# A recommender's embedding gathers and pair products: all 26 tables gathered into two buffers, pair products on VectorE

## The diff under test

All 26 tables are gathered, into two buffers that the groups use by turns. The row ids of all groups are made at the start, and the group loop is unrolled. The sums, the 27 vectors and the pair products stay with one sample to a partition: for each pair of tables VectorE multiplies the new two vectors with all vectors in front of them (a tensor-tensor with both inputs in SBUF, broadcast) and reduces over the 64 numbers, which gives the features of the top network; TensorE turns the 512 features in four blocks of 128. The dense layers run on up to 512 samples, and ScalarE does their ReLU. The one-hot path is gone.

```diff
         @block.gpsimd
...
+            pool.wait_ge(ids_ready, 1)
+            for g in range(groups):
+                if g == 1:
+                    pool.wait_ge(ids_ready, 2 if full == groups else 3)
+                for k in range(pairs):
+                    if g >= 2:
+                        pool.wait_ge(summed, pairs * (g - 2) + k + 1)
+                    for t in range(2 * k, 2 * k + 2):
                         for l in range(lookups):
                             pool.indirect_dma_start(
-                                out=fetched[:, k, t % 2, l, :], out_offset=None, in_=emb_rows,
-                                in_offset=bass.IndirectOffsetOnAxis(ap=row_ids[:, t, l:l + 1], axis=0),
-                            ).then_inc(gathered[k], 16)
...
-            with pool.Fori(1, groups):
-                pool.wait_ge(ids_ready, due_a)
-                pool.reg_add(due_b, due_a, 1)
-                gather(range(0, ids_a))
-                pool.wait_ge(ids_ready, due_b)
-                pool.reg_add(due_a, due_b, 1)
-                gather(range(ids_a, pairs))
+                                out=fetched[0:count[g], g % 2, t, l, :], out_offset=None, in_=emb_rows,
+                                in_offset=bass.IndirectOffsetOnAxis(ap=row_ids[0:count[g], g, t, l:l + 1], axis=0),
+                            ).then_inc(gathered[g % 2][k], 16)
...
         @block.vector
...
-            def make_onehot(n):
-                for k in range(batch):
-                    c = n * batch + k
-                    last = dve.tensor_scalar(onehot[:, n % ring * batch + k, :],
-                                             index_ps[0:chunk_rows, :, :].rearrange("p l b -> p (l b)"),
-                                             row_of[:, c:c + 1], None, ALU.is_equal)
-                last.then_inc(onehot_made, 1)
...
+            def make_ids(n, first, end):
+                dve.tensor_tensor(row_ids[0:n, first:end, :, :].rearrange("p g t l -> p g (t l)"),
+                                  raw_idx[0:n, first:end, :],
+                                  table_base[0:n, :].unsqueeze(1).to_broadcast([n, end - first, per_sample]),
+                                  ALU.add).then_inc(ids_ready, 1)
...
+            def sum_lookups(g, k):
+                dve.wait_ge(gathered[g % 2][k], 16 * 2 * lookups * (g // 2 + 1))
+                dve.tensor_reduce(vectors_of(g, 2 * k + 1, 2 * k + 3),
+                                  fetched[0:count[g], g % 2, 2 * k:2 * k + 2, :, :].rearrange("p t l d -> p t d l"),
+                                  AX.X, ALU.add).then_inc(summed, 1)
+
+            def multiply(g, k):
+                n = 2 * k + 2
+                shape = [count[g], 2, n, dim]
+                if k == 0:
+                    dve.wait_ge(x_ready, g + 1)
+                dve.wait_ge(summed, pairs * g + k + 1)
+                dve.tensor_tensor(products[0:count[g], k % 2, 0:2 * n * dim].rearrange("p (t i d) -> p t i d", t=2, d=dim),
+                                  vectors_of(g, 0, n).unsqueeze(1).to_broadcast(shape),
+                                  vectors_of(g, n - 1, n + 1).unsqueeze(2).to_broadcast(shape),
+                                  ALU.mult).then_inc(multiplied, 1)
+
+            def reduce_products(g, k):
+                n = 2 * k + 2
+                if k == 0 and g >= 2:
+                    dve.wait_ge(transposed, 2 * (g - 1))
+                dve.wait_ge(multiplied, pairs * g + k + 1)
+                dve.tensor_reduce(vec[0:count[g], g % 2, feature_start(k):feature_start(k) + 2 * n],
+                                  products[0:count[g], k % 2, 0:2 * n * dim].rearrange("p (i d) -> p i d", d=dim),
+                                  AX.X, ALU.add).then_inc(zreduced, 1)
+
+            for g in range(groups):
+                for k in range(pairs):
+                    sum_lookups(g, k)
+                    multiply(g, k)
+                    reduce_products(g, k)
...
         @block.tensor
...
+            def transposes(g):
+                if g > 0:
+                    pe.wait_ge(turned_made, 2 * g)
+                pe.wait_ge(zreduced, pairs * g + pairs - 2)
+                for c in range(1, chunks):
+                    last = pe.transpose(turn_ps[:, c, 0:count[g]], vec[0:count[g], g % 2, c * P:(c + 1) * P],
+                                        identity[0:count[g], 0:count[g]])
+                last.then_inc(transposed, 1)
+                pe.wait_ge(x_ready, min(g + 2, groups))
+                pe.wait_ge(zreduced, pairs * g + pairs)
+                pe.transpose(late_ps[:, dim:dim + count[g]], vec[0:count[g], g % 2, 0:P],
+                             identity[0:count[g], 0:count[g]]).then_inc(transposed, 1)
...
+            for g in range(groups):
+                transposes(g)
+                if g + 2 < groups:
+                    make_x(g + 2)
+                if g == spans[span_of[g]][-1]:
+                    top(span_of[g])
```

More of the change, by code:

```diff
@@ L13, with feature_start, dlrm_kernel @@
 P = 128
[L14 to L33, removed]
+LANES = 128
+FEATURES = 512
+X_AT = 448
+ONE_AT = 447
+def feature_start(pair):
+    if pair == 12:
+        return 0
+    if pair == 11:
+        return 52
+    return 128 + sum(4 * (k + 1) for k in range(pair + 1, 11))
+def dlrm_kernel(nc, dense, sparse_idx, emb, bw0, bb0, bw1, bb1, bw2, bb2, tw0, tw1, tb1, tw2, tb2, out):
+    dense_in, samples = dense.shape
+    _, tables, lookups = sparse_idx.shape
@@ L34, in dlrm_kernel @@
     rows_per_table = emb.shape[1]
     dim = emb.shape[2]
-    assert lanes == P and groups * lanes == samples
     vectors = tables + 1
-    assert 2 * dim == P and vectors <= Q
+    pairs = tables // 2
+    assert pairs == 13 and tables == 2 * pairs and 2 * dim == P
+    assert X_AT + dim == FEATURES and feature_start(0) + 4 <= ONE_AT
     h1, h2 = bw0.shape[1], bw1.shape[2]
-    t1, t2 = tw0x.shape[1], tw1.shape[2]
+    t1, t2 = tw0.shape[2], tw1.shape[2]
     kb1, kb2, kt1, kt2 = h1 // P, h2 // P, t1 // P, t2 // P
@@ L42, in dlrm_kernel @@
     assert kb1 == kt1 == 4 and kb2 == kt2 == 2
[L43 to L66, removed]
+    chunks = FEATURES // P
+    groups = -(-samples // LANES)
+    count = [min(LANES, samples - g * LANES) for g in range(groups)]
+    full = samples // LANES
+    spans = [range(b, min(b + 4, groups - 1)) for b in range(0, groups - 1, 4)] + [range(groups - 1, groups)]
@@ L68, in dlrm_kernel, with columns, width @@
+    span_of = {g: b for b, span in enumerate(spans) for g in span}
+    def columns(span):
+        return slice(span[0] * LANES, span[0] * LANES + sum(count[g] for g in span))
+    def width(span):
+        return sum(count[g] for g in span)
+    widest = max(width(span) for span in spans)
+    per_sample = tables * lookups
     emb_rows = emb.rearrange("t r d -> (t r) d")
-    kept_rows = emb[kept].rearrange("(p c) d -> p c d", c=chunks)
-    idx_by_lane = sparse_idx.rearrange("(p g) t l -> p (g t l)", g=groups)
@@ L71, in dlrm_kernel @@
-    per_group = tables * lookups
+    idx_flat = sparse_idx.rearrange("b t l -> b (t l)")
     with ExitStack() as ctx:
@@ L81, in sem @@
             return ctx.enter_context(nc.semaphore(name))
-        raw_idx = sb("raw_idx", [P, groups * per_group], I32)
-        row_ids = sb("row_ids", [P, tables, lookups], I32)
+        raw_idx = sb("raw_idx", [P, groups, per_sample], I32)
+        row_ids = sb("row_ids", [P, groups, tables, lookups], I32)
         base_int = sb("base_int", [P, tables, lookups], I32)
-        table_base = sb("table_base", [P, tables, lookups])
-        fetched = sb("fetched", [P, pairs, 2, lookups, dim])
-        sums = sb("sums", [P, pairs, 2, dim])
+        table_base = sb("table_base", [P, per_sample])
+        fetched = sb("fetched", [P, 2, tables, lookups, dim])
+        vec = sb("vec", [P, 2, FEATURES + tables * dim])
+        products = sb("products", [P, 2, 2 * tables * dim])
         identity = sb("identity", [P, P])
[L90 to L106, removed]
+        ones = sb("ones", [1, P])
+        dense_sb = sb("dense_sb", [dense_in + 1, samples])
         bw0_sb = sb("bw0_sb", [dense_in + 1, h1])
@@ L119, in dlrm_kernel @@
         tb2_sb = sb("tb2_sb", [1, 1])
[L120 to L132, removed]
+        turned = sb("turned", [P, 2, chunks, widest])
+        th1 = sb("th1", [P, kt1, widest])
+        th2 = sb("th2", [P, kt2, widest])
+        y = sb("y", [1, samples])
+        first_ps = ps("first_ps", [P, 4, 512])
+        second_ps = ps("second_ps", [P, 2, 512])
+        turn_ps = ps("turn_ps", [P, chunks, P])
+        late_ps = ps("late_ps", [P, 512])
         idx_first = sem("idx_first")
@@ L138, in dlrm_kernel @@
         base_made = sem("base_made")
-        rows_made = sem("rows_made")
         identity_made = sem("identity_made")
         consts_set = sem("consts_set")
+        pads_set = sem("pads_set")
         ids_ready = sem("ids_ready")
[L143 to L146, removed]
```

(181 more changed lines are left out.)

315 lines of the change are left out of this document (43 added, 272 removed).

## What the kernel has to compute

```python
x = dense_x                                   # (2048, 13)
for W, b in bot:                              # 13 -> 512 -> 256 -> 64
    x = relu(x @ W.T + b)
E = vmap(lambda tab, ix: tab[ix].sum(axis=1), in_axes=(0, 1), out_axes=1)(emb_tables, sparse_idx)
Tcat = concatenate([x[:, None, :], E], axis=1)         # (2048, 27, 64)
Z = einsum('bim,bjm->bij', Tcat, Tcat)
li, lj = tril_indices(27, k=-1)
h = concatenate([x, Z[:, li, lj]], axis=1)             # (2048, 415)
for i, (W, b) in enumerate(top):              # 415 -> 512 -> 256 -> 1
    h = h @ W.T + b
    h = sigmoid(h) if i == last else relu(h)
```

## The kernel as it stood

| | before |
|---|---|
| time, median of 3 runs | 2048.4 us (2048.15 to 2050.54) |
| span of the profiled execution, which is also its time | 3460.0 us |
| busy: PE, PEld, DVE | 1859.0, 909.1, 1521.3 us |
| busy: ACT, POOL | 360.4, 1524.1 us |
| gathers (L228, POOL DMA_INDIRECT) | 1604, 1522.3 us, 949 ns each |
| waits of POOL in front of gathers | 1833.0 us, of which for row ids (L327) 1353.7 |
| sums of four rows (L353, DVE) | 208, 200.1 us |
| one-hot matrices (L341, DVE) | 1500, 1006.6 us |
| mean granted TensorE clock | 0.655 |

### One profiled run, no edit

How to read it: one execution, slowest core, us unless ns; L and a number is a source line. 1 busy time by engine, 2 the same in 40 slices (tenths; PEclk the granted TensorE clock), 3 DMA queues, 4 the chain that set the end, 5 groups by cost and what they waited for, 6 DMA issues and landing times.

```text
span 3460.0 us, 20138 instructions
## 1 busy us (share of the span) xinstructions
PE 1859.0 (54%) x6326; PEld 909.1 (26%) x6326; DVE 1521.3 (44%) x3043; ACT 360.4 (10%) x1242; POOL 1524.1 (44%) x1614
## 2 busy tenths in 40 slices
PE   1544737537465373654746548455484553844537
PEld 0113213132141321313313123131231312413127
DVE  2533527336263362633715337154372542724424
ACT  1001001010010100101001010010100101001013
POOL 7564451544515435164351642526425264252640
PEclk7665757657576575665856658567585675855756
DMA  4110010100101001010010100101001010010100
GB/s 106 19 22 15 15 20 5 20 16 14 20 3 21 17 13 20 5 21 17 11 20 6 21 17 10 21 7 21 17 9 20 8 21 17 8 20 9 21 18 1
DMA packets 53387, 60.23 MB, mean 17 GB/s; under 512 B 26467, under 2 KB 26595, under 8 KB 53222
## 3 DMA queue, kind: packets, MB, share of 16 engines
q0 software_dynamic: 51328, 52.66, 8.1%
q1 hardware_dynamic: 1470, 6.56, 0.6%
q10 hardware_dynamic: 566, 0.73, 0.1%
HBM read 59.83 MB, written 0.01 MB: 17 GB/s over the span
## 4 chain that ended last, share of the span: by engine, by line
issue 35%; PE 29%; another core or an unknown queue 20%; DVE 13%; ACT 1%; DMA 0%; DVEq 0%; SPq 0%
PE low_ps L520 9%; PE high_mid_ps L520 8%; DVE onehot L341 6%; PE first_ps L567 4%; DVE z L401 4%; PE z_ps L552 3%; DVE sums L353 2%; PE rest_ps L496 1%; PE pair_ps L536 1%; PE first_ps L564 1%; PE first_ps L488 1%; ACT vec L282 1%; PE index_ps L508 0%; ACT z L292 0%
## 5 line engine op out<-in xcount | busy, mean ns | idle before, releaser
L228 POOL DMA_INDIRECT fetched<-in_emb,row_ids x1604 | 1522.3, 949 | 1833.0 <-DVE row_ids L327 1353.7
L341 DVE TENSOR_SCALAR onehot<-index_ps,row_of 125x512 bf16<-125x512 f32 x1500 | 1006.6, 742 | 921.8 <-remote 507.9
L520 PE MATMUL high_mid_ps<-onehot,high_mid 125*128 125x512 bf16 x1500 | 664.1, 443 | 349.3 <-issue 347.0
L520 PE MATMUL low_ps<-onehot,low 125*64 125x512 bf16 x1500 | 681.5, 454 | 306.1 <-issue 302.8
L552 PE MATMUL z_ps<-vec 64*128 64x112 f32 (+2 forms) x1088 | 260.0, 423 | 662.3 <-issue 266.5
L401 DVE COPY z<-z_ps 32x28 f32<-32x28 f32 (+2 forms) x1088 | 222.1, 204 | 872.5 <-remote 562.0
L552 PEld LDWEIGHTS z_ps<-vec 64*128 64x128 f32 x1088 | 237.1, 321 | 700.4 <-ACT z L292 404.2
L520 PEld LDWEIGHTS low_ps<-onehot,low 125*64 125x64 bf16 x1500 | 167.1, 111 | 756.1 <-issue 756.1
L520 PEld LDWEIGHTS high_mid_ps<-onehot,high_mid 125*128 125x128 bf16 x1500 | 147.4, 98 | 749.0 <-issue 747.4
L292 ACT ACTIVATE z<-z_ps 32x28 f32<-32x28 f32 (+2 forms) x1088 | 223.9, 206 | 733.6 <-remote 562.1
L279 ACT ACTIVATE vec<-pair_ps 64x512 f32<-64x512 f32 x64 | 55.5, 866 | 2050.6 <-PE pair_ps L536 1072.7
(11 more groups left out here) (44 smaller groups left out, 315.7 us busy)
## 6 DMA issues: line engine op xcount, KB each, us to landing
fetched<-in_emb,row_ids POOLq DMA_INDIRECT x1604
raw_piece<-in_emb SPq DMA_DIRECT2D x4, 781.2 KB
tw0z_sb<-in_tw0z SPq DMA_DIRECT2D x1, 1792.0 KB
raw_idx<-in_sparse_idx SPq DMA_DIRECT2D x1, 780.0 KB, 5.9
bw_sb<-in_bw ACTq DMA_DIRECT2D x1, 512.0 KB
tw_sb<-in_tw SPq DMA_DIRECT2D x1, 512.0 KB
tw0x_sb<-in_tw0x SPq DMA_DIRECT2D x1, 128.0 KB
dense_sb<-in_dense ACTq DMA_DIRECT2D x1, 104.0 KB
```

Source lines behind the costliest of these rows:

```text
L228: pool.indirect_dma_start(out=fetched[:, k, t % 2, l, :], out_offset=None, in_=emb_rows, in_offset=bass.IndirectOffsetOnAxis(ap=row_ids[:, ...
L341: last = dve.tensor_scalar(onehot[:, n % ring * batch + k, :], index_ps[0:chunk_rows, :, :].rearrange("p l b -> p (l b)"), row_of[:, c:c + ...
L520: last = pe.matmul(rows, w, onehot[:, slot * batch + k, :], start=(opens and k == 0), stop=(closes and k == batch - 1))
```

## Timing with the edit

Change in run time: +18.9%.

| | before | after |
|---|---|---|
| time, median of 4 runs each | 2048.29 us (2048.15 to 2050.54) | 2435.78 us (2435.12 to 2438.15) |
| ratio after to before | | 1.1892, 95% interval 1.1875 to 1.1909 |
| span of the profiled execution | 3460.0 us | 2436.3 us |
| busy: PE, DVE, POOL | 1859.0, 1521.3, 1524.1 us | 213.1, 1057.3, 1905.1 us |
| gathers | 1604, 949 ns each | 1664, 1144 ns each |

The account below looks back on a forecast made before the run. GpSimd's unbroken stream of row gathers was taken to bound the kernel. 1664 x 1.248 us and a 24 us tail give 2105 us; 296 us of gathers held by pair products make 2400 us, range 2290 to 2490.

Parts of the forecast that it names:

- an unbroken stream of gathers: GpSimd's row gathers in the old kernel's timed runs: 1604 at 1.248 us make 2002 of 2048 us.
- 9 us of held gathers: Old kernel: about 9 us lost where gathers take 2.65 and 1.87 us instead of 0.94.
- about 33 us of work behind the last pair: End of the old kernel: some 33 us of work behind the last pair of tables, within the 2048 us sum.
- The work taken from TensorE and VectorE would give nothing: Removing the one-hot work from TensorE and VectorE takes away work that is off the path.
- Gathers alone would give 2105 us: New kernel's GpSimd: 60 gathers added, 1664 x 1.248 = 2077 us, with a tail of about 24 us, 2105 us.
- A gather waits for a tensor-tensor with two SBUF inputs but not for a reduction: A gather beginning during such a VectorE instruction waits for its end, 2.65 and 1.87 us instead of 0.94; reductions do no harm.
- The size, 296 us: New pair products on VectorE delay gathers by about 18.5 us a group, 296 us in 16 groups.
- half a period: Pair products: each delays one gather by its length less the time until that gather, taken as half a gather's period.
- VectorE was put at 85 us a group: VectorE's whole work in the new kernel, about 85 us a group, keeps pace with the gathers.
- The rival: Old kernel hung on VectorE and TensorE, 0.30 us issue is profile-only; new takes 1664 x 0.95 plus 320, 1900 us; faster 0.04.

## Afterwards

### Why the prediction was right

The prediction was 2400 us in a range of 2290 to 2490, slower with a chance of 0.95; measured were 2435.8 us, slower by 18.9%. The main cause: VectorE's pair products, multiplies with both inputs in SBUF, hold up GpSimd's gathers, which set the time of the kernel, and cost 333 us. With one of the two inputs read from PSUM and all else kept, the kernel took 2106.3 us; with that input copied to another place in SBUF, it took 2402.6 us.

- The kernel before was bound by an unbroken stream of gathers, 1.248 us each, though its profiled run shows GpSimd waiting for row ids for 1354 us. This was right. It was read from the sum alone: 4 us ahead of the first gather, 1604 x 1.248, 9 us of held gathers and about 33 us of work behind the last pair make 2048 us, the measured time, with no room for other waits. The 33 us stand in no row of the stretched profile; in three variants of the old kernel with unstretched profiles 31 to 32 us passed from the start of the last gather to the end, which leaves the sum within 2 us. 60 gathers more in the old kernel, with only the sums and row ids that belong to them, took it to 1.035 times its time (2125.1 beside 2052.9 us), and 128 fewer took it to 1891.6 us.
- The work taken from TensorE and VectorE would give nothing. Right: their busy time fell by 1646 and 464 us, and none of it showed.
- Gathers alone would give 2105 us, 1664 x 1.248 and a tail of 24 us. Right: the version in which the products hold none, with one input in PSUM, took 2106.3 us, and from the start of the last gather to the end the changed kernel took 2436.3 - 2413.3 = 23 us.
- A gather waits for a tensor-tensor with two SBUF inputs but not for a reduction. Right; it was read from long gathers of the old kernel, eight among 1604 (2.65 and 1.87 us where others take 0.94). The Trainium skill, page "SBUF — State Buffer", section "Who interferes with whom", says that a VectorE instruction with two SBUF inputs contends with a GpSimd instruction that reads SBUF. The runs agree for the gather, whose row ids lie there: 3.14 us beside a multiply with both inputs in SBUF, 0.94 us with one in PSUM.
- The size, 296 us, was the one term that was off; it measured 333, and the 37 us between them are the miss of the forecast. The length of the multiplies was right (26.5 us a group forecast, 421.2 / 16 = 26.3 measured). What failed was the step that took the time from a multiply's start to the next gather as half a period, 0.62 us. It is no chance value: VectorE is set off by a gather's landing, so the multiplies begin at much the same lead before the next gather, 0.31 us on average. The loss was 421 - 333 = 88 us short of the multiplies' length, 0.43 us for each of 208: the lead, and 0.12 us more because a held gather ends 0.82 us behind its multiply and not a whole 0.94. That this phase sets the size was shown by shifting it: a useless reduction in front of every multiply brought the kernel to 2463.1 us when short and to 2290.9 us when long enough that each multiply began just behind a gather. The prediction had no reason for one phase rather than another, so how near 2400 us it came within that span was luck; its range, 2290 to 2490, holds both of these versions.
- VectorE was put at 85 us a group and took 1057 / 16 = 66; it waited for rows in either case, so this changed nothing.

The rival, by which the old kernel hung on VectorE and TensorE, the 0.30 us between gathers belong to the profile alone and the new kernel takes 1900 us, is ruled out: in the timed runs of the old kernel 60 gathers more cost 72 us, 1.20 us each and not 0.95, and the changed kernel's span with those gaps, 2436.3 us, is its measured time (2435.8).

### What to carry to other kernels

Where GpSimd's indirect gathers set the time, count their instructions first, and then look for long gathers in the timeline and for the VectorE instruction beside each: there a tensor-tensor with both inputs in SBUF is paid twice, once on VectorE, where it may be free, and once on GpSimd (333 us of the 421 us of multiplies here). Reading one input from PSUM removed the cost even with a second sum of 1.02 us for every pair to put it there, and did so in the old kernel too, where eight such instructions at the start, also cut in four, were worth 0.4% (0.9959, interval 0.9946 to 0.9973). A profile that is much longer than the timed runs can show waits that the timed runs don't have; whether they are real is told by adding or taking away some of the work that one believes to be the limit.

### What the runs showed of the hardware

- A gather of 64 rows took 0.906 us in place of 0.944 for 128, with the same 0.30 us in front of it: 64 rows more cost 0.04 us of 1.25. Even if the first 64 cost as much, over 90% of the time is paid by the instruction. By that estimate gathers with few rows are nearly as dear as full ones; fewer than 64 were not tried.
- A useless reduction on VectorE in front of each multiply made the kernel faster by 145 us, where it moved the multiplies to begin just behind a gather (2290.9 us). Cutting the products into pieces of 896 elements gave nothing (2432.0 us: 504 of 512 pieces held a gather), and pieces of 384 elements, which with their reduction take 1.06 us, brought the kernel to 2169.4 us.
